# Embedding lookup with an MLP: copies and the sum on VectorE, 256 rows on ScalarE's queue, half a table picked by TensorE

**Profiler page.** How to read it: one execution, slowest core, us unless ns; L and a number is a source line. 1 busy time by engine, 2 the same in 40 slices (tenths; PEclk the granted TensorE clock), 3 DMA queues, 4 the chain that set the end, 5 groups by cost and what they waited for, 6 DMA issues and landing times.

```text
span 248.6 us, 1578 instructions
## 1 busy us (share of the span) xinstructions
PE 109.5 (44%) x386; PEld 64.8 (26%) x386; DVE 5.8 (2%) x22; ACT 20.5 (8%) x42; POOL 97.3 (39%) x109
## 2 busy tenths in 40 slices
PE   2675530007200036000070019999999400089895
PEld 0162220003100013000030015555555200045584
DVE  3010000000000000000000000000000000000021
ACT  1000000000000000000000000111111000001242
POOL 4767777777777777777772000000000000000000
PEclk9999575555755556655568557999999955559999
DMA  7993424455243343323221000000000000000000
GB/s 197 298 188 58 57 54 50 50 52 54 55 57 45 62 44 58 57 43 62 54 48 26 0 1 4 2 2 1 2 5 2 1 2 2 2 0 0 1 20 24
DMA packets 9020, 10.82 MB, mean 44 GB/s; under 512 B 2906, under 2 KB 7379, under 8 KB 9011
## 3 DMA queue, kind: packets, MB, share of 16 engines
q0 software_dynamic: 3264, 6.69, 18.8%
q1 hardware_dynamic: 4624, 3.80, 5.1%
q10 hardware_dynamic: 1123, 0.23, 0.5%
HBM read 10.45 MB, written 0.26 MB: 43 GB/s over the span
## 4 chain that ended last, share of the span: by engine, by line
SPq 54%; issue 34%; PE 10%; ACT 1%; DMA 0%; DVE 0%; ACTq 0%
SPq L170 47%; SPq L167 6%; PE first_layer L269 3%; PE first_layer L293 2%; PE total L264 2%; PE mlp L305 1%; SPq L159 1%; PE total L299 1%; PE turn L252 1%; ACT late_t L411 1%; DMA emb<-in_L_rec_tables 0%; PE turn L284 0%; PE total L313 0%; SPq L156 0%; ACT y L420 0%
## 5 line engine op out<-in xcount | busy, mean ns | idle before, releaser
L188 POOL DMA_INDIRECT emb<-in_L_rec_tables,row_idx x101 | 95.3, 944 | 31.8 <-issue 30.5
L269 PE MATMUL first_layer<-emb_t,w 128*128 128x512 f32 x96 | 57.2, 727 | 103.1 <-issue 84.8
L269 PEld LDWEIGHTS first_layer<-emb_t,w 128*128 128x128 f32 x96 | 19.7, 225 | 124.2 <-issue 102.0
L407 ACT COPY emb_t<-turn 128x512 f32<-128x512 f32 x24 | 14.0, 585 | 210.7 <-remote 127.1
L264 PE MATMUL total<-emb,ident 128*128 128x256 f32 x96 | 28.2, 421 | 0.0
L252 PE MATMUL turn<-ident,emb 128*128 128x128 f32 x96 | 16.9, 303 | 24.7 <-DMA emb<-in_L_rec_tables 23.0
L252 PEld LDWEIGHTS turn<-ident,emb 128*128 128x128 f32 x96 | 13.9, 160 | 40.4 <-DMA emb<-in_L_rec_tables 23.2
L264 PEld LDWEIGHTS total<-emb,ident 128*128 128x128 f32 x96 | 18.9, 219 | 1.8
L374 DVE TENSOR_SCALAR h<-first_layer,vec_cols 128x128 f32<-128x128 f32 x4 | 1.4, 350 | 225.4 <-PE first_layer L293 225.4
L293 PE MATMUL first_layer<-late_t,w 128*128 128x128 f32 x32 | 5.4, 292 | 1.2 <-ACT late_t L411 0.8
L293 PEld LDWEIGHTS first_layer<-late_t,w 128*128 128x128 f32 x32 | 4.2, 190 | 2.6 <-ACT late_t L411 2.6
(11 more groups left out here) (35 smaller groups left out, 17.8 us busy)
## 6 DMA issues: line engine op xcount, KB each, us to landing
emb<-in_L_rec_tables SPq DMA_DIRECT2D x256, 0.5 KB
w<-in_L_rec_W SPq DMA_DIRECT2D x2, 1152.0 KB
emb<-in_L_rec_tables,row_idx POOLq DMA_INDIRECT x101
w<-in_L_rec_W SPq DMA_DIRECT2D x1, 768.0 KB, 5.2
w<-in_L_rec_W SPq DMA_DIRECT2D x1, 256.0 KB
out<-y SPq DMA_DIRECT2D x4, 64.0 KB, 1.6
w<-in_L_rec_W ACTq DMA_DIRECT2D x1, 128.0 KB
cat_sb<-in_r_cat_features ACTq DMA_DIRECT2D x1, 52.0 KB
```

The costliest lines, as they stand in the source:

```text
L188: nc.gpsimd.indirect_dma_start(emb[:, t, c, :], None, rows, bass.IndirectOffsetOnAxis(ap=index, axis=0)).then_inc(landed, 16)
L269: mm = nc.tensor.matmul(first_layer[k][:, :], w1[:, t, chunk(k)], emb_t[:, step % SLOTS, :], start=False, stop=False, skip_group_check=True)
L407: nc.scalar.copy(emb_t[:, step % SLOTS, :], turn[step % 2][:, :]).then_inc(copied, 1)
```

**Old kernel.**

- time, median of 3 runs: 247.88 us (247.73 to 248.07)
- the profiled execution's own time, and its span: 250.44 us, 248.6 us
- TensorE busy / its weight loads: 109.5 us (44%) / 64.8 us (26%)
- GpSimd busy, 109 instructions: 97.3 us (39%)
- ScalarE busy / VectorE busy: 20.5 us (8%) / 5.8 us (2%)
- chain that ended last: line 170 (SyncE's row DMA) / "issue": 47% / 34%
- mean DMA rate over the span: 44 GB/s

**Reference program.**

```python
emb = jax.vmap(lambda tab, idx: tab[idx])(tables, cat_features)   # (26, 512, 128)
emb_btd = jnp.transpose(emb, (1, 0, 2))
wide_num = jax.nn.relu(numerical @ w_wide + b_wide)
cat_sum = jnp.sum(emb_btd, axis=1)
linear_output = cat_sum + wide_num
x = jnp.concatenate([numerical, emb_btd.reshape(numerical.shape[0], T * D)], axis=1)
x = jax.nn.relu(x @ W1 + b1)          # 3341 -> 256
x = jax.nn.relu(x @ W2 + b2)          # 256 -> 128
dnn_output = x @ W3 + b3              # 128 -> 1
return jax.nn.sigmoid(dnn_output + linear_output)   # (512, 128)
```

**Modification.** ScalarE's queue fetches chunks 0 and 1 of table 0 by rows, as SyncE's does chunks 2 and 3. Chunks 2 and 3 of table 22 are not gathered: SyncE loads the whole table in 13 pieces, two of them early and the others after every 20 rows, VectorE makes 49 one-hot blocks from the indices, and TensorE picks the rows by 49 products (in its steps 2 to 21). GpSimd gathers 98 tiles. VectorE does the copies of turned tables that ScalarE did, and adds the turned tables to a sum in SBUF; TensorE's sum by products with the identity goes, and one product a chunk turns the sum back at the end.

```diff
+BY_SCALAR = [(0, 0), (0, 1)]
+PICK_TABLE = 22
+PICK_FROM = 2
+PICK_RING = 6
+PICK_STEPS = (2, 22)
+PICK_PIECE = 4
+ROWS_A_PIECE = 20
...
+        def load_piece(eng, i):
+            lo, hi = i * PICK_PIECE, (i + 1) * PICK_PIECE
+            if hi <= PER:
+                eng.dma_start(block_rows[:, lo:hi, :],
+                              tables[PICK_TABLE, 0:PER * P, :].rearrange("(p j) d -> p j d", j=PER)[:, lo:hi, :]
+                              ).then_inc(blocks_loaded[i], 16)
+            else:
+                eng.dma_start(block_rows[0:REST, PER, :], tables[PICK_TABLE, PER * P:V, :]).then_inc(blocks_loaded[i], 16)
...
+        def load_places(eng, t, c, lo):
+            regs = [eng.alloc_register(f"at{c}_{lo + i}") for i in range(REGS)]
+            eng.load(regs, cat_byte[t * CH + c:t * CH + c + 1, lo:lo + REGS])
+            return regs
+
+        def fetch_row(eng, reg, t, c, b):
+            at = eng.snap(reg, donate=True, min_val=0, max_val=(V - 1) * ROW)
+            eng.dma_start(emb[b:b + 1, t, c, :].bitcast(U8), row_bytes[t:t + 1, bass.ds(at, ROW)]
+                          ).then_inc(fetched[t, c], 16)
...
+            for n, (t, c, lo) in enumerate(batches):
+                regs = load_places(sp, t, c, lo)
+                for i in range(REGS):
+                    fetch_row(sp, regs[i], t, c, lo + i)
+                    done = n * REGS + i + 1
+                    if done % ROWS_A_PIECE == 0 and done // ROWS_A_PIECE + 1 < PIECES:
+                        load_piece(sp, done // ROWS_A_PIECE + 1)
...
             def sum_table(step):
                 t = ORDER[step]
-                for i in range(2):
-                    nc.tensor.matmul(total[i][:, 0:B // 2], ident[:, :], emb[:, t, i:CH:2, :],
-                                     start=(step == 0), stop=False, skip_group_check=True)
...
+            def pick_block(j):
+                if j % PICK_PIECE == 0:
+                    pe.wait_ge(blocks_loaded[j // PICK_PIECE], 16)
+                pe.wait_ge(hot_ready, j + 1)
+                n = P if j < PER else REST
+                mm = nc.tensor.matmul(pick_bank[:, 0:PW], block_rows[0:n, j, :], hot[0:n, j % PICK_RING, :],
+                                      start=(j == 0), stop=(j == PER))
+                mm.then_inc(hot_used, 1)
...
             for step in range(BODY):
                 turn_table(step)
+                for j in blocks(step):
+                    pick_block(j)
                 sum_table(step)
+                if step == BODY - 2:
+                    sum_picked()
...
+            def turn_sum(c):
...
+                nc.tensor.matmul(final[c % 2][:, 0:D], emb_sum[:, chunk(c)], ident[:, :],
+                                 start=True, stop=False, skip_group_check=True)
...
+            def hot_block(j):
+                if j >= PICK_RING:
+                    dve.wait_ge(hot_used, j - PICK_RING + 1)
+                nc.vector.tensor_scalar(hot[:, j % PICK_RING, :], pick_row[:, :], row_no[:, j:j + 1], None, ALU.is_equal
+                                        ).then_inc(hot_ready, 1)
...
+            for step in range(BODY):
+                n = width(ORDER[step])
+                dve.wait_ge(turned, step + 1)
+                if step >= SLOTS:
+                    dve.wait_ge(used, step - SLOTS + 1)
+                nc.vector.tensor_copy(emb_t[:, step % SLOTS, 0:n], turn[step % 2][:, 0:n]).then_inc(copied, 1)
...
+                    nc.vector.tensor_tensor(emb_sum[:, 0:n], turn[step % 2][:, 0:n], emb_sum[:, 0:n], ALU.add
+                                            ).then_inc(added, 1)
+                if step >= PICK_STEPS[0]:
+                    for j in blocks(step + 1):
+                        hot_block(j)
...
-            for step in range(BODY):
-                act.wait_ge(turned, step + 1)
-                if step >= SLOTS:
-                    act.wait_ge(used, step - SLOTS + 1)
-                nc.scalar.copy(emb_t[:, step % SLOTS, :], turn[step % 2][:, :]).then_inc(copied, 1)
+            act.wait_ge(bytes_ready, 1)
+            for t, c in BY_SCALAR:
+                for lo in range(0, P, REGS):
+                    regs = load_places(act, t, c, lo)
+                    for i in range(REGS):
+                        fetch_row(act, regs[i], t, c, lo + i)
+                    del regs
+            act.wait_ge(hot_used, BLOCKS)
+            nc.scalar.copy(pick_t[:, :], pick_bank[:, 0:PW]).then_inc(pick_copied, 1)
```

More of the change, by code:

```diff
@@ L29, in build, with elsewhere, width, blocks @@
     TILES = LATE * CH
+    PER = V // P
+    REST = V - PER * P
+    BLOCKS = PER + 1
     ROW = D * 4
+    PW = (CH - PICK_FROM) * P
+    PC = PICK_FROM * P
+    PIECES = PER // PICK_PIECE + 1
+    assert 0 < REST <= P and PER % PICK_PIECE == 0
     assert B == CH * P and D == P and H2 == P and KH == 2 and T * CH <= P and W1_CUTS[-1] == T
     ORDER = [*range(1, BODY - 3), 0, *range(BODY - 3, BODY)]
-    assert len(ORDER) == BODY and all(t == 0 for t, c in BY_SYNC)
-    BODY_TILES = [(0, 0)] + [(t, c) for t in ORDER for c in range(CH) if (t, c) != (0, 0) and (t, c) not in BY_SYNC]
-    def by_pool(t):
-        return sum((t, c) not in BY_SYNC for c in range(CH))
+    assert len(ORDER) == BODY and all(t == 0 for t, c in BY_SYNC + BY_SCALAR)
+    def elsewhere(t, c):
+        return (t, c) in BY_SYNC + BY_SCALAR or (t == PICK_TABLE and c >= PICK_FROM)
+    FIRST = ORDER[0]
+    BODY_TILES = [(t, c) for t in ORDER for c in range(CH) if not elsewhere(t, c)]
+    def by_pool(t):
+        return sum(not elsewhere(t, c) for c in range(CH))
+    def width(t):
+        return PC if t == PICK_TABLE else B
+    def blocks(step):
+        lo, hi = PICK_STEPS
+        return range((step - lo) * BLOCKS // (hi - lo), (step + 1 - lo) * BLOCKS // (hi - lo)) if lo <= step < hi else range(0)
     rows = tables.rearrange("t v d -> (t v) d")
@@ L57, in chunk @@
             return slice(c * P, (c + 1) * P)
-        def total_of(c):
-            return total[c % 2][:, chunk(c // 2)]
         first_cat = sb("first_cat", [P, 1], I32)
@@ L93, in build @@
         late_t = sb("late_t", [P, TILES, P])
+        emb_sum = sb("emb_sum", [P, B])
         h1 = sb("h1", [P, KH, B])
@@ L96, in build @@
         y = sb("y", [P, CH, D])
+        block_rows = sb("block_rows", [P, BLOCKS, D])
+        pick_cat = sb("pick_cat", [P, PW], I32)
+        pick_lim = sb("pick_lim", [P, PW])
+        pick_neg = sb("pick_neg", [P, PW])
+        pick_row = sb("pick_row", [P, PW])
+        row_int = sb("row_int", [P, BLOCKS], I32)
+        row_no = sb("row_no", [P, BLOCKS])
+        hot = sb("hot", [P, PICK_RING, PW])
+        pick_t = sb("pick_t", [P, PW])
         first_layer = [bank(f"first_layer{k}") for k in range(KH)]
@@ L100, in build @@
         mlp = [bank(f"mlp{i}") for i in range(2)]
-        total = [bank(f"total{i}") for i in range(2)]
+        final = [bank(f"final{i}") for i in range(2)]
         idx_bank, num_bank = mlp
-        wide_cols, vec_place = mlp[0][:, 0:CH], mlp[1][:, 0:KH + 2]
+        wide_bank, vec_bank = final
+        pick_bank = mlp[1]
         first_loaded = sem("first_loaded")
@@ L122, in build @@
         bytes_ready = sem("bytes_ready")
-        fetched = {tile: sem(f"fetched{tile[0]}_{tile[1]}") for tile in BY_SYNC}
+        fetched = {tile: sem(f"fetched{tile[0]}_{tile[1]}") for tile in BY_SYNC + BY_SCALAR}
+        pick_cat_loaded = sem("pick_cat_loaded")
+        blocks_loaded = [sem(f"blocks_loaded{i}") for i in range(PIECES)]
+        row_int_ready = sem("row_int_ready")
+        row_no_ready = sem("row_no_ready")
+        pick_steps = sem("pick_steps")
+        hot_ready = sem("hot_ready")
+        hot_used = sem("hot_used")
+        pick_copied = sem("pick_copied")
+        pick_added = sem("pick_added")
         num_turned = sem("num_turned")
@@ L133, in build @@
         copied = sem("copied")
+        added = sem("added")
         used = sem("used")
@@ L138, in build @@
         late_copied = sem("late_copied")
+        late_added = sem("late_added")
         h1_low_done = sem("h1_low_done")
@@ L155, in _ @@
             with nc.allow_non_contiguous_dma(reason="one index for each partition"):
-                sp.dma_start(first_cat[:, :], cat[0:1, 0:P].rearrange("a p -> p a")).then_inc(first_loaded, 16)
+                sp.dma_start(first_cat[:, :], cat[FIRST:FIRST + 1, 0:P].rearrange("a p -> p a")).then_inc(first_loaded, 16)
             for i, loaded in enumerate(w1_loaded):
@@ L160, in _ @@
                              ).then_inc(loaded, 16)
-            sp.wait_ge(bytes_ready, 1)
[L164 to L172, removed]
+                if i == 0:
+                    sp.dma_start(pick_cat[:, :], cat[PICK_TABLE, PC:B].partition_broadcast(P)).then_inc(pick_cat_loaded, 16)
+                if i == 1:
+                    load_piece(sp, 0)
+                    load_piece(sp, 1)
+            sp.wait_ge(bytes_ready, 1)
+            batches = [(t, c, lo) for t, c in BY_SYNC for lo in range(0, P, REGS)]
```

(127 more changed lines are left out.)

**Effect.** Slower: a run takes 1.1% more time than it did.

The changed kernel takes 252.16 us (median of 15 runs, 249.55 to 257.08), the kernel before 248.97 us beside it (247.73 to 250.51). The ratio is 1.0114, with a 95% interval of 1.0081 to 1.0147: slower by about 1%. The ratio leaves out executions more than 1.5% above the fastest of their kernel, and the one profiled here is such a one (257.7 us, span 255.9 us). A second profile of the changed kernel, shown with the experiments, has a span of 246.6 us, and the profile before has 248.6 us: single profiles show where the time goes, but only the ratio shows the 1%.

The account below looks back on a forecast made before the run. Row fetches of table 0 set the end: ScalarE's, held until about 142 us, then take 103 us, landing near 245 us; with the tail 272 us, or 265 us with some 20 rows out early. Range 205 to 284 us.

Parts of the forecast that it names:

- What bounds the kernel: At the end: SyncE's one-by-one fetches of table 0's rows, last landing at 218.7 us before the change, then 30 us of work.
- What four gathers fewer give: In GpSimd's gathers: four times 1.24 us saved, slow stretch 5 us shorter, SyncE's rows ending about 4 us sooner.
- ScalarE's rows: On ScalarE's queue: held until about 142 us, some 20 rows out early, 256 rows at 0.40 us, end 265 to 272 us.
- the prediction's own sum: At the end: SyncE's rows about 4 us sooner and a tail of about 27 us, giving near 241 us.
- The reason it gave for a slower one: On ScalarE's queue: held in the slow stretch like its copy, idle 22.56 us, so few rows out; slower had chance 0.54.
- The case set aside: On the row queues: ScalarE's runs abreast of SyncE's, ending near 241 us; faster had chance 0.44.
- the tail: After the last row: 30 us of work falls to about 27 us, without TensorE's sums of 0.87 us for four tables.

**Why the prediction had the size wrong, and the direction right by luck.**

The prediction was 265 us, 7% slower; measured was about 1% slower. The change makes the kernel slower because the loads for the pick, a whole table in 13 pieces and its indices, were put into the one queue that sets the end, SyncE's. With those loads alone left out it took 245.39 us, 0.984 of the kernel before (0.979 to 0.988); with them, on the same chip, the ratio was 1.014 (1.003 to 1.024), and over 15 runs 1.011 (252.16 us against 248.97 us). That is about 3%, some 7 us.

- **What bounds the kernel: right.** The prediction said that the last of SyncE's 256 row fetches, and some 30 us of work behind it, set the end. In the profile after, the last row lands at 225.6 us of 255.9 us. With half of the rows on each queue, and two gathers more for it, the kernel took 223.0 us, and TensorE's catching up became the limit.
- **What four gathers fewer give: right in the main.** The slow stretch, in which rows go out slowly until GpSimd's gathers are worked off, was forecast to end 5 us sooner. In three profiles with 98 gathers it ended at 141.8 to 143.8 us instead of 147.4 us. Leaving out 32 gathers more ended it at 98.2 us and brought the time to 212.12 us. A row cost 2.8 us in the stretch, where the prediction reckoned with some 1.8 us.
- **ScalarE's rows: the step that failed.** The prediction took ScalarE's idle time in the slow stretch (a copy that waited 22.56 us) as a sign that its queue would get few rows out there, some 20 by its end, and added some 24 us for the rows that would be left. But from 60 to 80 us ScalarE's queue issued seven rows, as did SyncE's; it had 66 out by 142 us, and issued its last row at 217.8 us, ahead of SyncE at 224.4 us. The long wait of an engine's copy said nothing about the pace of its DMA queue. With ScalarE's rows taken away and two gathers put back the kernel took 251.68 us, no faster.
- **The direction: luck.** Without that step the prediction's own sum gave 241 us, a faster kernel. The reason it gave for a slower one did not hold, and the loads that do make it slower had no price in its sum.
- **The case set aside, 241 us if ScalarE kept pace, missed two terms.** The first is the loads: it named the 13 pieces in SyncE's queue and gave them no price. Nine of them stood in the chain after the slow stretch, at 0.40 us each with its gap (0.28 us for the last, smaller one), some 3.5 us. The rows began at 10.4 us instead of 7.3 us, 3.1 us more, since the last issue of W1, behind the early pieces, took 3.65 us where it had taken 1.00 us. The second is the tail, forecast at 27 us because TensorE's sums would go from it. It measured 30.3 us, and 29.6 us without the pick as well, where neither sums nor picking products are left. There TensorE waits for four copies of 0.70 us; the sums had covered that wait. 241 us with 6.6 us and 3.3 us more is 251 us, about the measured 252.16 us. This sum is an estimate from one profile. That the late start costs its 3.1 us each time is not shown: in a second profile the rows began at 10.9 us, and yet 40 were out by 40 us, against 35 in the kernel before.
- **Loads or the pick's other work?** The 49 one-hot blocks and products and the copies on VectorE stayed when only the loads went, and the kernel came out faster than before. TensorE has slack until the last row lands: between 205 and 225 us it is busy for 0.7 us of 20. What the loads cost by the time they hold the queue, and what by their traffic, was not tried apart; the same loads on another queue would tell.

A page of the Trainium skill, "DMA: Bandwidth & Descriptors", section "Issuing engines are not separate DMA queues", says that DMAs from several engines share the same DMA engines and that issuing from more of them only saves issue time. The trace agrees that issue time is saved: with the pick's loads in place, 256 rows on SyncE's queue alone were out at 218.1 us, and 512 on two queues at 224.4 us in one profile and 215.7 us in another. Another page of the Trainium skill, "Perfetto Trace Analysis", section "DMA Instruction — HWDGE (DVE, Sync)", describes a descriptor generator that is shared by two sequencers and locked for each DMA (the section names DVE and Sync, here ScalarE and SyncE issue); by that rule two queues could wait for each other. The trace shows no such wait: SyncE's median row DMA took 228 ns with ScalarE's queue running and without it.

**What to carry to other kernels.**

Before work is moved, find the queue on the chain that ended last and put nothing more into it: here each late load held that queue, and with it the chain, for 0.4 us, while 49 one-hot blocks and products on engines with slack cost nothing that could be measured. Price every instruction that a change adds to that queue, the small loads too, and those ahead of the first row. Judge a DMA queue's pace by its own issues in the trace, or by those of another queue in the same stretch, not by how long the same engine's compute instructions wait. And before work is taken off an engine, see what it covers: TensorE's sums had hidden the wait for a copy, and nothing was won when they went.

**What the runs showed of the hardware.**

While GpSimd's indirect gathers are being worked off, a row on either queue costs four steps of 0.70 us (seven rows in 20 us); afterwards the same row takes 0.32 us. The stretch grows by 1.36 to 1.43 us for each gather of 128 rows (66, 98, 100 and 102 gathers), longer than the 1.25 us at which GpSimd issues them in the kernel before, and it runs on after the last one: in the kernel before the last gather instruction ends at 132.2 us and the stretch at 147.4 us. Copies are held in it whichever engine makes them: ScalarE's waited 22.56 us before it began as the stretch ended, VectorE's 20.03 us, and one 37.2 us in the run without the loads. What the instructions wait for inside it, the profile doesn't show. How many rows get out before the stretch sets in varies from one execution to the next, 19 to 46 of SyncE's by 40 us in the profiles with all 256 rows on that queue; between two profiles of the changed kernel, with 19 and 40, the last row's landing differs by 8.6 us.
